# Gate and up projections of MLP chunks 3 to 6 by one level of Strassen's algorithm

### What is the reference?

```python
DM, INTER = 512, 1792                 # x: 8 x 128 tokens of 512
h2 = rmsnorm(h, ln2_w)                # [1024, 512]
mlp = silu(h2 @ gate_w.T) * (h2 @ up_w.T) @ down_w.T   # gate_w, up_w: [1792, 512]; down_w: [512, 1792]
h = h + mlp
```

### What does the change do?

Chunks 3 to 6 (c = 2 to 5) compute their 512 gate and up columns as a 2 x 2 block product with seven block products in place of eight. The weights are laid out on the host so that four 512-column blocks of a chunk are the four blocks of the matrix. GpSimd makes the four weight sums of a chunk (`gate_s12`, `gate_s34`) and the low halves of seven blocks in place of four; for the third chunk the sums stand at the end of its program for the first chunk. The sums of the tokens (t2, t3, t4, g1; t1, the fourth of the attention's set, is replaced by g1) are made once, by GpSimd and VectorE, in the first two chunks and the third. VectorE gathers the products from the banks (`gate_adds`), ScalarE copies the first product out and takes silu in place. Before the down steps of a chunk TensorE makes the first product of the next. Loads of chunks 3 to 6 come in two pieces. The additions of x to three of the eight token blocks move behind the second chunk's last step, and the first two context rests move behind additions to the residual.

```diff
@@ -328,6 +342,19 @@
         def wo_turn(g, h):
 
             return 4 * g + ((h + 1) % 4 if is_last(g) else h) + 1
+
+        def gl(c):
+
+            return 4 * c if isinstance(c, int) and c < 2 else 7 * c - 6
+
+        def gm(c):
+
+            return 4 * c if isinstance(c, int) and c < 2 else 14 * c - 20
+
+        def gu_block(i):
+
+            return quad((A11, None, None, None, None, A12, A22)[i]) if i not in gs_blk else \
+                w_raw[:, 0, gs_blk[i] * 512:gs_blk[i] * 512 + 512]
 
         def quad(x):
 
...
@@ -442,10 +460,44 @@
             sp_eng.dma_start(raw_b[:, 0:1024], w_dn[1]).then_inc(ld_dn, 16)
             for i in range(4, 8):
                 load_ctx(i)
-            with sp_eng.Fori(1, MLP_IT - 1) as c:
-                next_mlp(c)
-
-            sp_eng.wait_ge(gu_l, 4 * MLP_IT)
+            def load_g(c):
+
+                sp_eng.dma_start(quad(A11), w_gu[bass.ds(c, 1), :, 0:512].rearrange("a p n -> (a p) n"))\
+                    .then_inc(ld_g11, 16)
+
+            def load_g_rest(c):
+
+                sp_eng.dma_start(raw_a[:, 512:2048], w_gu[bass.ds(c, 1), :, 512:2048].rearrange("a p n -> (a p) n"))\
+                    .then_inc(ld_gu, 16)
+
+            def load_dn(c):
+
+                sp_eng.dma_start(raw_b[:, 0:1024], w_dn[bass.ds(c, 1)].rearrange("a p n -> (a p) n"))\
+                    .then_inc(ld_dn, 16)
+
+            def next_fast(c):
+
+                sp_eng.wait_ge(gs_done, 4 * c + 4)
+                sp_eng.wait_ge(gu_l, gl(c) + 1)
+                load_g(c + 1)
+                sp_eng.wait_ge(dn_l, 2 * c + 2)
+                load_dn(c + 1)
+                sp_eng.wait_ge(gu_l, gl(c) + 7)
+                load_g_rest(c + 1)
+
+            sp_eng.wait_ge(gu_l, gl(2))
+            load_g(2)
+            load_g_rest(2)
+            sp_eng.wait_ge(dn_l, 4)
+            load_dn(2)
+            with sp_eng.Fori(2, MLP_IT - 2) as c:
+                next_fast(c)
+            sp_eng.wait_ge(dn_l, 2 * MLP_IT - 2)
+            load_dn(MLP_IT - 1)
+            sp_eng.wait_ge(gu_l, gl(MLP_IT - 1))
+            sp_eng.dma_start(raw_a[:, :], w_gu[MLP_IT - 1]).then_inc(ld_gu, 16)
+
+            sp_eng.wait_ge(gu_l, gl(MLP_IT - 1) + 4)
             sp_eng.dma_start(raw_a[:, :], w_q[0]).then_inc(ld_q, 16)
             sp_eng.wait_ge(dn_l, 2 * MLP_IT)
...
+            def gate_rhs(i, k):
+
+                if i == 0:
+                    return act_part(act_hi, k, 1), act_part(act_lo, k, 1)
+                if i in (4, 5):
+                    return act_part(act_hi, 2 + k, i - 4), act_part(act_lo, 2 + k, i - 4)
+                return {1: t2, 2: t3, 3: g1, 6: t4}[i][k]
+
+            def gate_prod(c, i):
+
+                pe.wait_ge(gu_l, gl(c) + i + 1)
+                if i == 0:
+                    pe.wait_ge(*((h_done, 8) if isinstance(c, int) and c == 2 else (ga_done, 12 * c - 22)))
+                elif i == 1:
+                    pe.wait_ge(h_done, 4 * c)
+                elif i == 3:
+                    pe.wait_ge(gc_done, 2 * c + 6)
+                elif i > 3:
+                    pe.wait_ge(ga_done, 12 * c - 14 + {4: 0, 5: 2, 6: 6}[i])
+                if isinstance(c, int) and c == 2 and i in (1, 2, 3, 6):
+                    pe.wait_ge(gt_lo, {1: 12, 2: 12, 3: 14, 6: 16}[i])
+                for m in range(2):
+                    for k in range(2):
+                        c0 = GU_COL + i % 4 * 512 + (2 * m + k) * P
+                        b_hi, b_lo = gate_rhs(i, k)
+                        t = mm3(bank[G_PAIR[i][m]][:, :], w_hi[:, c0:c0 + P], w_lo[:, c0:c0 + P], b_hi, b_lo,
+                                k == 0, k == 1)
+                    t.then_inc(gu_mm, 1)
+
+            def mlp_fast(c, more=True):
+
+                for i in range(1, 7):
+                    gate_prod(c, i)
+                if more:
+                    gate_prod(c + 1, 0)
+                for b in range(B):
+                    dn_step(c, b)
 
             def dn_step(c, b):
                 pe.wait_ge(hlo_done, 4 * c + 2 * (b // HALF) + 2)
@@ -745,8 +835,11 @@
 
             mlp_step(0)
             mlp_step(1)
-            with pe.Fori(2, MLP_IT - 1) as c:
-                mlp_step(c)
+            gate_prod(2, 0)
+            mlp_fast(2)
+            with pe.Fori(3, MLP_IT - 2) as c:
+                mlp_fast(c)
+            mlp_fast(MLP_IT - 2, more=False)
...
@@ -1274,7 +1367,74 @@
                         wq_hi(1)
                         wkv_hi(0, 0)
                         wkv_hi(0, 1)
-                if not last:
+                    if second and m_i == 0:
+                        t_round_g(t3, t3_raw, gt_pool, 13)
+                    if second and m_i == 2:
+                        t_round_g(t2, t2_raw, gt_dve, 15)
+                if first:
+                    for i in range(4):
+                        gu_hi(1, i)
+                if second:
+                    gb_hi(2, 0)
+                    gb_hi(2, 1)
+                    act.wait_ge(x_add, 8)
+                    t_round_g(g1, g1_raw, gt_pool, 19)
+                    gb_hi(2, 2)
+                    gb_hi(2, 3)
+
+            def t_round_g(t, raw, step, seen):
+
+                for k in range(2):
+                    act.wait_ge(step, seen + k)
+                    A(t[k][0], raw[k], ACT.Copy).then_inc(gt_hi, 1)
+
+            def gb_hi(c, i):
+
+                act.wait_ge(*((ld_g11, 16 * c) if i == 0 else (gs_done, 4 * c + {2: 1, 1: 2, 3: 3, 4: 4}[i])
+                              if i in gs_blk else (ld_gu, 16 * c + 16)))
+                act.wait_ge(gu_mm, gm(c) + (2 * i - 6 if i > 3 else
+                                            0 if isinstance(c, int) and c == 2 else (-4, -2, 0, -6)[i]))
+                A(w_hi[:, GU_COL + i % 4 * 512:GU_COL + i % 4 * 512 + 512], gu_block(i), ACT.Copy).then_inc(gu_h, 1)
+
+            def silu_fast(c, x):
+
+                m, n = x % 2, x // 2
+                act.wait_ge(ga_done, 12 * c - 10 + 2 * n + m + 1)
+                gate = (gu2, gp1)[n][m]
+                A(gate, gate, ACT.Silu).then_inc(silu_done, 1)
+
+            def mlp_fast(c, more=True):
+
+                peeled = isinstance(c, int) and c == 2
+                for m in range(2):
+                    act.wait_ge(gu_mm, gm(c) + m + 1)
+                    act.wait_ge(h_done, 4 * c)
+                    if peeled:
+                        act.wait_ge(x_add, 8)
+                    A(gp1[m], bank[G_PAIR[0][m]][:, :], ACT.Copy).then_inc(gc_done, 1)
+                gb_hi(c, 4)
+                dn_hi(c, 0)
+                gb_hi(c, 5)
+                dn_hi(c, 1)
+                gb_hi(c, 6)
+                if peeled:
+                    act.wait_ge(cx_l, 8)
+                    t_round_g(t4, t4_raw, gt_dve, 19)
+                if more:
+                    gb_hi(c + 1, 0)
+                silu_fast(c, 0)
+                silu_fast(c, 1)
+                h_split(c, 0)
+                h_split(c, 1)
+                silu_fast(c, 2)
+                silu_fast(c, 3)
+                h_split(c, 2)
+                h_split(c, 3)
+                if more:
+                    gb_hi(c + 1, 1)
+                    gb_hi(c + 1, 2)
+                    gb_hi(c + 1, 3)
+                else:
                     for i in range(4):
                         gu_hi(c + 1, i)
 
...
@@ -1707,15 +1869,110 @@
                     if m_i == 0:
                         dn_rest(c, 0)
                         dn_rest(c, 1)
-                    if second and m_i < 3:
-                        for b in ((0, 1), (2, 3, 4), (5, 6, 7))[m_i]:
+                    if second and m_i < 2:
+                        for b in ((0, 1), (2, 3, 4))[m_i]:
                             add_x(b)
+                    if first and m_i == 0:
+                        gate_t3()
+                    if first and m_i == 2:
+                        gate_t1(0)
                     if last and m_i == 1:
                         wq_rest(0)
                         wq_rest(1)
                         wkv_rest(0, 0)
                         wkv_rest(0, 1)
-                if not last:
+                if first:
+                    for i in range(4):
+                        gu_rest(1, i)
+                    gate_t1(1)
+                    gate_s12(2)
+                    gate_s34(2)
+                if second:
+                    add_x(5)
+                    gb_rest(2, 0)
+                    add_x(6)
+                    add_x(7)
+                    for i in range(1, 4):
+                        gb_rest(2, i)
+
+            def g_op(o, x, y, op, seen):
+
+                if seen:
+                    pool.wait_ge(gt_pool, seen)
+                TT(o, x, y, op).then_inc(gt_pool, 1)
+
+            def gate_t3():
+
+                pool.wait_ge(n_lo, 12)
+                for k in range(2):
+                    g_op(t3_raw[k], b21[k][1], b11[k][1], ALU.subtract, 0)
+                for k in range(2):
```

(203 more changed lines are left out.)

### Where does the old version spend its time?

How to read it: one execution, slowest core, us unless ns; L and a number is a source line. 1 busy time by engine, 2 the same in 40 slices (tenths; PEclk the granted TensorE clock), 3 DMA queues, 4 the chain that set the end, 5 groups by cost and what they waited for, 6 DMA issues and landing times.

```text
span 985.9 us, 15661 instructions
## 1 busy us (share of the span) xinstructions
PE 947.1 (96%) x4926; PEld 785.0 (80%) x4926; DVE 637.7 (65%) x1421; ACT 487.0 (49%) x1358; POOL 524.2 (53%) x432
## 2 busy tenths in 40 slices
PE   4998999999999999989999999999999999999895
PEld 3766688888888888878888888888888888888782
DVE  4755553522312257978768778768768778778877
ACT  4766442422231246645545644654645645555554
POOL 4345533844433456865575674673773764854323
PEclk9999999999999999999999999999999999999997
DMA  6100122310111111010110110110110120110002
GB/s 222 67 20 2 42 83 92 107 64 0 64 64 64 43 65 36 23 44 22 44 45 22 43 53 11 43 53 11 43 57 6 43 64 0 44 53 12 1 1 85
DMA packets 18024, 45.69 MB, mean 46 GB/s; under 512 B 2176, under 2 KB 2816, under 8 KB 16704
## 3 DMA queue, kind: packets, MB, share of 16 engines
q1 hardware_dynamic: 17984, 45.20, 13.8%
HBM read 43.10 MB, written 2.10 MB: 46 GB/s over the span
## 4 chain that ended last, share of the span: by engine, by line
PE 80%; DVE 6%; POOL 5%; issue 3%; DMA 2%; ACT 2%; SPq 0%; POOLq 0%; DVEq 0%; ACTq 0%
PE bank L511 23%; PE bank L513 23%; PE bank L512 23%; PE bank L828 4%; PE bank L838 2%; POOL w_lo L1580 2%; DMA raw_a<-in_w_q 1%; POOL res L1698 1%; PE bank L522 1%; DVE pb L2299 1%; PE bank L597 1%; PE bank L572 1%; PE bank L815 1%; DVE bst L2129 1%; POOL pb L1837 1%
## 5 line engine op out<-in xcount | busy, mean ns | idle before, releaser
L511 PE MATMUL bank<-act_hi,w_hi 128*128 128x512 f32 x448 | 183.0, 409 | 1.6 <-DVE act_lo L1942 1.6
L513 PE MATMUL bank<-act_hi,w_lo 128*128 128x512 f32 x448 | 175.3, 391 | 0.0
L512 PE MATMUL bank<-act_lo,w_hi 128*128 128x512 f32 x448 | 175.2, 391 | 0.0
L1837 POOL TENSOR_TENSOR pb<-pb,prec 128x512 f32<-128x512 f32 x64 | 66.9, 1045 | 167.4 <-DVE prec L2308 167.3
L1580 POOL TENSOR_TENSOR w_lo<-raw_a,w_hi 128x512 fp32r<-128x512 f32 x101 | 130.3, 1301 | 35.1 <-ACT w_hi L1302 19.7
L1371 ACT ACTIVATE pb<-pb,nmax 128x128 f32<-128x128 f32 x256 | 99.4, 392 | 45.1 <-DVE nmax L2303 45.1
L511 PE MATMUL bank<-w_hi,ot_hi 128*128 128x512 f32 x256 | 106.3, 415 | 1.1 <-DVE ot_lo L1942 0.6
L1580 POOL TENSOR_TENSOR h_lo<-hb,h_hi 128x512 fp32r<-128x512 f32 x28 | 37.4, 1336 | 120.4 <-ACT h_hi L1243 120.4
L511 PEld LDWEIGHTS bank<-act_hi,w_hi 128*128 128x128 f32 x448 | 84.8, 189 | 20.4 <-issue 4.4
L513 PE MATMUL bank<-w_hi,ot_lo 128*128 128x512 f32 x256 | 100.5, 393 | 0.0
L512 PE MATMUL bank<-w_lo,ot_hi 128*128 128x512 f32 x256 | 100.2, 392 | 0.0
(11 more groups left out here) (233 smaller groups left out, 2328.4 us busy)
## 6 DMA issues: line engine op xcount, KB each, us to landing
raw_a<-in_w_gu SPq DMA_DIRECT2D x7, 1024.0 KB, 5.2
raw_a<-in_w_q SPq DMA_DIRECT2D x28, 256.0 KB, 3.3
raw_b<-in_w_kv SPq DMA_DIRECT2D x8, 512.0 KB, 3.3
raw_b<-in_w_dn SPq DMA_DIRECT2D x7, 512.0 KB, 3.6
raw_b<-in_w_o SPq DMA_DIRECT2D x7, 512.0 KB, 4.9
raw_a<-in_w_o SPq DMA_DIRECT2D x14, 256.0 KB, 3.9
res<-in_x SPq DMA_DIRECT2D x8, 256.0 KB, 6.6
raw_b<-in_ctx_t SPq DMA_DIRECT2D x8, 256.0 KB, 3.1
```

The lines of the kernel that those rows point to most:

```text
L511: mm(o, l_hi, r_hi, start=first, stop=False)
L512: mm(o, l_hi, r_lo, start=False, stop=False)
L513: return mm(o, l_lo, r_hi, start=False, stop=last)
L1837: TT(pb[:, jj % 2, :, :], pb[:, jj % 2, :, :], prec[:, jj % 2, :].unsqueeze(2).to_broadcast([P, GH, L]), ALU.mult).then_inc(p_norm, 1)
```

### How fast was the old version?

| | before |
|---|---|
| median of three runs | 987.85 us |
| the profiled execution's own time | 988.12 us |
| its span in the trace | 985.9 us |
| TensorE busy (matmul) | 947.1 us, 96% |
| VectorE busy | 637.7 us, 65% |
| ScalarE busy | 487.0 us, 49% |
| GpSimd busy | 524.2 us, 53% |
| TensorE's share of the chain that ended last | 80% |
| granted TensorE clock from 122 to 360 us | 1.00 |
| weights of a chunk (1 MB), issue to landing | 5.2 us median of seven; 7.2 us for the third chunk |

### What was expected?

The prediction took TensorE to bound the kernel through the MLP. From 987.85 us it subtracted 10.9 for fewer matmuls and added 15 for GpSimd's wait at the start, giving about 992 us, range 984 to 998.

### Faster or slower?

Change in run time: +0.64%.

| | before | after |
|---|---|---|
| median | 987.94 us (984.72 to 988.99, six runs) | 993.82 us (992.93 to 995.11, six runs) |
| ratio | 1 | 1.0064, interval 1.0049 to 1.008 |
| span of the profiled execution | 985.9 us | 991.5 us |
| TensorE busy | 947.1 us | 940.8 us |
| VectorE, GpSimd busy | 637.7, 524.2 us | 696.4, 578.6 us |

The forecast was 992.0 us, in a range of 984 to 998. TensorE has less work and GpSimd and VectorE have 54 and 59 us more; the time rose by 5.9 us.

What follows compares the result with a forecast made beforehand.

Steps and rivals of the forecast that it cites:

- The mechanism: First to second chunk: GpSimd, in order, waits for the third chunk's weights before making the second chunk's low halves; 15 us lost.
- The forecast's way to a faster kernel: Second chunk: context pieces free their buffers earlier once GpSimd stands still, so its wait is short; 978 us, faster chance 0.12.
- The loss: Second chunk's start: first down matmul moves from 191.34 us to about 206, 15 us lost.
- the landing: Third chunk's weights, in SyncE's queue behind four context pieces: issued at 186.5 us, landed near 193.
- the ten operations behind it: GpSimd after the weights land: four weight sums, h, two down weights, two additions of x, h; 13 us at 1.3 each.
- the sum: Whole kernel: 987.85 - 10.9 + 15 = about 992 us.
- a way to a clear loss: GpSimd's queue or after the gap: slower operations or a lower clock, 997 us; slower by over 0.5% chance 0.42.
- The saving: Gate and up of four chunks: 84 matmuls each instead of 96, 48 fewer at 0.227 us, 10.9 us.
- a steady chunk would keep its saving: Steady chunks: low halves of h are ready 2 to 3 us before the down projection, so the 10.9 us is kept.
- The work of making the token sums: First chunks: extra sums go to DVE, ACT and GpSimd; the forecast's sum has no term for making them.

### Why was the prediction right, with two terms mis-sized?

The forecast said that the change gives back more than it saves and puts the time near 992 us; it came out at 993.82 against 987.94.

- **The mechanism held.** The main cause of the loss is one wait: at the end of its program for the first chunk GpSimd stands before the third chunk's weight sums until SyncE, behind four context pieces, has loaded those weights, and the second chunk's low halves come behind it in its program. TensorE stood 14.4 us for them. Two separate edits show it: with only the four sums moved into the second chunk the kernel took 982.97 us, and with only the load put ahead of the context pieces 983.59 us. Both are faster than before. The forecast's way to a faster kernel, that the context pieces free their buffers earlier once GpSimd stands still, was seen, but small: VectorE's rests of the first pair took 1.29 us in place of 3.27, and the four pieces went out within 5.4 us where they took 6.7.
- **The loss was put at 15 us and measured 17.3.** The gap itself was sized well (14.4 us), in part because misses met: the landing was put near 193 us and came at 191, as SyncE issued the load at 184.0 and not 186.5 (0.8 us of this is a lead that the profiled execution had before the change begins to act), and the ten operations behind it took 13.7 us and not 13. What the sum left out is 2.9 us on top, 14 matmuls at half clock behind the gap, which the forecast named only as a way to a clear loss: the granted clock was 0.50 there and the matmuls started every 0.427 us. The Trainium skill, "TensorE: Matmul & The Clock Gate", section "What's actually happening", has the array at 1.2 GHz when idle and at 2.4 GHz when busy; this trace agrees, with 0.427 us from start to start behind the gap against 0.227 before it. With the gap filled by 60 matmuls that nothing reads the clock stayed at 1.00, yet the kernel took 993.55 us, no clear difference: the down steps then waited for GpSimd again (1.02 and 0.93 us), and over the chunks only 1.3 us came back. The clock is mostly a symptom of the wait.
- **The saving was put at 10.9 us and came to 10.0 in this trace**: from the third addition to the residual in the second chunk to that in the seventh it took 155.33 us where it took 165.34. That a steady chunk would keep its saving was nearly right: it takes 30.36 us where it took 32.74, without a wait of more than 0.2 us. Its matmuls on the token sums are a little slower, though: where the same products read plain blocks of the tokens a chunk takes 30.03 us. That is 1.0 us in the three steps from the third chunk to the sixth, and about what is missing from the 10.9.
- **The work of making the token sums was put at nothing.** In the changed kernel the wait hides it. Once the wait is gone it shows: with the weight sums moved the kernel took 982.97 us, and with the token sums left out as well (plain blocks in their place, as many matmuls) 976.34, 11.5 under before. In the trace 4.3 us of this lie in the two steps from the first chunk to the third, where the sums are made and first read.
- **That the sum came within 1.8 us is partly luck.** Both terms missed to the same side: 17.3 - 10.0 = 7.3 us, where the forecast had 4.1. In the spans it is 5.6, as the profiled execution of the changed kernel gained 0.8 us ahead of the change (clock 1.00 against 0.83 from 80 to 90 us) and 0.9 behind the MLP, which no term of the sum holds. By medians it is 5.9 us, with 0.49% to 0.80% as the interval; the forecast had given a loss of over 0.5% a chance of 0.42 and a change within 0.5% one of 0.46.

### What carries over to other kernels?

When work is pulled ahead in an engine's program, follow what each operation of it waits for, back through the load queue: here an idle stretch of 19 us, made by four sums of 1.3 us, turned a gain of 10 us into a loss. Size the start of a new scheme apart from its steady part, since the saving is counted there and the price is paid in the chunks ahead of it. And read idle time as spare only if the engine reaches its next needed operation in time.

### What did the runs show of the hardware?

VectorE slowed beside GpSimd where both its operands came from SBUF, the on-chip memory that holds the kernel's tiles. The same pair of context rests in the second chunk takes 1.29 us in the changed kernel, where GpSimd stands still, and 3.29 us in the run with the four weight sums moved into the second chunk, where GpSimd makes low halves of weights and adds x beside it; before the change it took 3.27 us, beside the same work. GpSimd's pair of low halves takes 3.02 us beside them, and 2.49 in the changed kernel, where VectorE mostly stands at that time. A product hb, which has one of its operands from a bank of TensorE's results, took 0.68 us beside GpSimd and 0.69 without. First the row of the kernel before, then those of the changed kernel, then those of the run with the sums moved:

```profile
178.80 3.27 DVE L1942 TENSOR_TENSOR ctx_lo<-raw_b,ctx_hi 128x512 fp32r<-128x512 f32 x2 [2.26 <-ACT ctx_hi L1250]
```

```profile
174.94 0.69 DVE L2422 TENSOR_TENSOR hb<-sg,bank 128x512 f32<-128x512 f32 x1 [1.40 <-ACT sg L1328]
177.89 1.29 DVE L2201 TENSOR_TENSOR ctx_lo<-raw_b,ctx_hi 128x512 fp32r<-128x512 f32 x2 [2.26 <-ACT ctx_hi L1343]
```

```profile
180.54 3.29 DVE L2202 TENSOR_TENSOR ctx_lo<-raw_b,ctx_hi 128x512 fp32r<-128x512 f32 x2 [2.26 <-ACT ctx_hi L1343]
180.27 3.02 POOL L1742 TENSOR_TENSOR w_lo<-raw_b,w_hi 128x512 fp32r<-128x512 f32 x2
191.80 0.68 DVE L2423 TENSOR_TENSOR hb<-sg,bank 128x512 f32<-128x512 f32 x1
```

The Trainium skill, "SBUF — State Buffer", section "Who interferes with whom", says that only the port pair shared by VectorE and GpSimd contends, as an exclusive lock. The times agree that the two contend; they do not show that one waits for the whole of the other's operation. VectorE's share of 70% in the profile page of the changed kernel doesn't say, then, what work can be added beside a busy GpSimd.

The clock fell within the 14.4 us gap and after one of 2.96 us in the run with the load put ahead, where it was 0.50 for some 3 us; in the 2.23 us gap of the run with the sums moved it was 1.00 (columns: stretch, its length, busy time and count of PE, PEld, DVE, ACT, POOL, granted clock, DMA share, GB/s):

```profile
196.00:199.00 3.00, 2.98 (x7) 2.40 (x8) 3.00 (x3) 0.00 (x0) 3.00 (x2) 0.50 0.00 0
196.00:198.30 2.30, 0.08 (x1) 0.11 (x2) 2.30 (x5) 0.79 (x2) 0.08 (x1) 1.00 0.07 30
```

Matmuls on the token sums run a little slower: a steady chunk takes 30.36 us with them and 30.03 us when the same products read plain token blocks; from start to start they take 0.23 to 0.24 us, the others 0.227. No run here tells why.
